# Regrouping the hidden units of eight experts so that one gate pattern serves all blocks of a group

### What does this kernel compute?

```python
logits = tokens @ router_w.T
probs = softmax(logits); rw, re = top_k(probs, 2); rw = rw / rw.sum(-1)
combine = zeros((N, 8)).at[arange(N)[:, None], re].set(rw)
out = tokens
for e in range(8):
    h = gelu(tokens @ w1[e] + b1[e])
    y = h @ w2[e] + b2[e]
    out = out + combine[:, e:e+1] * y
```

### Which lines change?

A block no longer holds one expert: it holds 16 units of each of the eight. The columns of w1a are picked with a stride of eight, and the rows of w2a and b1a are loaded in the matching order, in eight transfers each. One spread matmul per group now fills a bank that serves all eight blocks, and VectorE multiplies two blocks in one instruction. That instruction is issued one pair ahead and stands in front of the small steps of its loop step. TensorE makes the hidden values three blocks ahead instead of two.

```diff
-        pick = sb("pick", [TALL, EXPERTS, P], f16)
+        w1a_units = w1a[:, :, :, :].rearrange("p s e (j m) -> p s (e j) m", j=UNITS)
+        pick = sb("pick", [TALL, P], f16)
...
-                mm = pe.matmul(bank[b][:, :], w1a[:, s, e, :], turned_x(pre, i, g)[:, t, :], start=n == 0, stop=n == 2)
+                mm = pe.matmul(bank[b][:, :], w1a_units[:, s, :, e], turned_x(pre, i, g)[:, t, :], start=n == 0, stop=n == 2)
...
-        def spread_pe(pe, g, e):
-            m = EXPERTS * g + e
-            held(pe, (rows_copied, g + 1), (weighed, m - 1))
-            pe.matmul(bank[SPREAD_BANKS[e % 2]][:, :], pick[:, e, :], gate_rows[:, g % 2, :], start=True, stop=True)\
+        def spread_pe(pe, g):
+            held(pe, (rows_copied, g + 1), (weighed, EXPERTS * (g - 1)))
+            pe.matmul(bank[SPREAD_BANKS[g % 2]][:, :], pick[:, :], gate_rows[:, g % 2, :], start=True, stop=True)\
               .then_inc(spread, 1)
...
-            held(dve, (fired, m + 1), (spread, m + 1))
-            dve.tensor_tensor(hid[e % H_RING], hid[e % H_RING], bank[SPREAD_BANKS[e % 2]][:, :], ALU.mult)\
-               .then_inc(weighed, 1)
+            held(dve, (fired, m + 2), (spread, g + 1))
+            both = hid_ring[:, e:e + 2, :]
+            dve.tensor_tensor(both, both, bank[SPREAD_BANKS[g % 2]][:, :].unsqueeze(1).broadcast_to([P, 2, GW]), ALU.mult)\
+               .then_inc(weighed, 2)
...
-        AHEAD = 2
+        AHEAD = 3
...
         def experts_dve(dve, g):
             for e in range(EXPERTS + 1):
-                if e < EXPERTS:
-                    weigh_dve(dve, g, e)
+                if e == 0:
+                    weigh_dve(dve, g, 0)
+                if e % 2 == 0 and e + 2 < EXPERTS:
+                    weigh_dve(dve, g, e + 2)
...
-                    for dst, name in ((b1a[:, :], "b1a"), (b1b[:, :], "b1b"), (b2b[:, :], "b2b"), (acol[:, :], "acol")):
+                    for dst, name in ((b1b[:, :], "b1b"), (b2b[:, :], "b2b"), (acol[:, :], "acol")):
                         sp.dma_start(dst, a[name]).then_inc(rest_loaded, 16)
+                    for k in range(EXPERTS):
+                        sp.dma_start(b1a[UNITS * k:UNITS * (k + 1), :],
+                                     a["b1a"][:, k:k + 1].rearrange("(j m) o -> j (m o)", j=UNITS),
+                                     allow_slow_non_contiguous=True).then_inc(rest_loaded, 16)
...
-                    sp.dma_start(w2a[:, :, :], a["w2a"]).then_inc(w2a_loaded, 16)
+                    for k in range(EXPERTS):
+                        sp.dma_start(w2a[UNITS * k:UNITS * (k + 1), :, :],
+                                     a["w2a"][:, k, :].rearrange("(j m) d -> j m d", j=UNITS)).then_inc(w2a_loaded, 16)
```

More of the change, by code:

```diff
@@ L19 @@
 EXPERTS = 8
+UNITS = D // EXPERTS
 WSCALE = 64.0
@@ L759, in rows_act @@
         def rows_act(act, i, b):
-            held(act, (terms_turned, i + 1), (spread, EXPERTS * (i - 1)), (mixed_in, EXPERTS * (i - 2) + 1))
+            held(act, (terms_turned, i + 1), (spread, i - 1), (mixed_in, EXPERTS * (i - 2) + 1))
             act.activation(gate_rows[:, i % 2, :], terms_bank(b), ACT.Copy).then_inc(rows_copied, 1)
         def b2_split_act(act):
-            held(act, (rest_loaded, 160))
+            held(act, (rest_loaded, 160 + 16 * (EXPERTS - 1)))
             act.activation(b2_split[:, :], b2a[:, :], ACT.Copy).then_inc(b2_hi, 1)
@@ L850, in mix_pe @@
             if e == 0:
-                held(pe, (rows_copied, g + 1), (b2_lo, 1), (w2a_loaded, 16), (out_added, g - 1))
+                held(pe, (rows_copied, g + 1), (b2_lo, 1), (w2a_loaded, 16 * EXPERTS), (out_added, g - 1))
                 pe.matmul(out_bank[:, :], b2_split[:, :], gate_rows[:, g % 2, :], start=True, stop=False)
@@ L884, in w_a_pe @@
             pe.wait_ge(g_loaded, 64)
-            pe.wait_ge(rest_loaded, 160)
+            pe.wait_ge(rest_loaded, 160 + 16 * (EXPERTS - 1))
             pe.matmul(bank[6][:, 0:2], wT, acol[:, :], start=True, stop=True).then_inc(w_a_ready, 1)
@@ L1036, in attention_pe @@
             hidden_pe(pe, 0, 0, 3)
-            spread_pe(pe, 0, 0)
-            spread_pe(pe, 0, 1)
+            spread_pe(pe, 0)
             turn_back_pe(pe, A, pairs - 1, 1)
@@ L1179, in experts_pe @@
                     mix_pe(pe, g, e)
[L1180 to L1183, removed]
+                if e + 1 == EXPERTS and g < LAST:
+                    spread_pe(pe, g + 1)
                 if g > 0:
@@ L1693, in _ @@
                     gp.wait_ge(terms_made, 5)
-                    gp.tensor_copy(pick[:, :, :], pick_row[:, :].unsqueeze(2).broadcast_to([TALL, EXPERTS, P]))\
+                    gp.tensor_copy(pick[:, :].rearrange("t (e j) -> t e j", j=UNITS),
+                                   pick_row[:, :].unsqueeze(2).broadcast_to([TALL, EXPERTS, UNITS]))\
                       .then_inc(terms_made, 1)
```

### What did one profiled run look like?

The page is one execution under the profiler, slowest core; times in us unless marked ns, Lnnn a source line. Parts: engine busy times, 40 slices in busy tenths (PEclk is TensorE's granted clock), DMA queues, the critical chain, the costliest instruction groups (busy, mean ns, idle before and its releaser), DMA issues.

```text
span 252.1 us, 4878 instructions; the slowest of 8 cores (250.3 to 252.1 us)
## 1 busy us (share of the span) xinstructions
PE 233.2 (92%) x1573; PEld 159.3 (63%) x1573; DVE 196.3 (78%) x619; ACT 155.9 (62%) x274; POOL 123.4 (49%) x173
## 2 busy tenths in 40 slices
PE   2799889999999998999998999999999989799896
PEld 1566548777777776777786754454554525598695
DVE  2779999888989899998977638968479687765544
ACT  3564776557686776777657765634745736873451
POOL 3689999666567799567001341262752360200200
PEclk9999999999999999999999999999999999999999
DMA  6875875464432434590000000000000000000000
GB/s 170 261 265 170 248 200 166 167 251 169 151 127 74 177 143 166 200 303 1 3 0 0 3 1 0 0 3 0 3 3 1 0 0 3 1 0 3 0 3 21
DMA packets 6830, 21.79 MB, mean 86 GB/s; under 512 B 1515, under 2 KB 4246, under 8 KB 4502
## 3 DMA queue, kind: packets, MB, share of 16 engines
q1 hardware_dynamic: 6512, 21.22, 25.6%
q10 hardware_dynamic: 294, 0.26, 0.3%
HBM read 21.35 MB, written 0.13 MB: 85 GB/s over the span
## 4 chain that ended last, share of the span: by engine, by line
PE 70%; DVE 11%; ACT 6%; issue 6%; POOL 3%; DMA 2%; ACTq 1%; DVEq 0%; POOLq 0%
PE bank L579 15%; PE bank L495 12%; PE bank L539 10%; PE bank L854 8%; PE bank L823 5%; PE bank L1525 3%; PE bank L1613 3%; DVE z L516 2%; PE bank L837 2%; PE bank L1588 2%; DMA bias_row<-in_bv 2%; DVE pT L552 2%; ACT z L528 2%; PE bank L232 1%; ACT z L1364 1%
## 5 line engine op out<-in xcount | busy, mean ns | idle before, releaser
L470 POOL TENSOR_SCALAR mask_slot<-slotA 128x256 bf16<-128x256 int32 x56 | 64.8, 1157 | 21.7 <-DVE mx L516 18.5
L557 ACT ACTIVATE pT<-bank 128x512 f16<-128x512 f32 x64 | 38.0, 598 | 29.8 <-PE bank L539 29.5
L579 PE MATMUL bank<-pT,v 128*128 128x256 f16 x384 | 51.4, 273 | 0.0
L552 DVE TENSOR_TENSOR pT<-bank,pT 128x512 f16<-128x512 f32 x64 | 42.9, 686 | 9.3 <-ACT pT L557 8.3
L495 PE MATMUL bank<-xT,tT 128*128 128x512 f16 x192 | 44.3, 380 | 0.0
L539 PE MATMUL bank<-ident,z 128*128 128x128 f32 x256 | 38.4, 274 | 4.0 <-DVE pT L552 3.1
L579 PEld LDWEIGHTS bank<-pT,v 128*128 128x128 f16 x384 | 37.5, 98 | 3.8
L539 PEld LDWEIGHTS bank<-ident,z 128*128 128x128 f32 x256 | 29.7, 140 | 9.9 <-issue 5.1
L516 DVE CUSTOM_DVE_ANT_0 z<-bank,mask_slot 128x512 f32<-128x512 f32 x56 | 35.2, 684 | 0.6
L854 PE MATMUL bank<-hid_ring,w2a 128*128 128x512 f32 x64 | 33.7, 610 | 1.1 <-DVE hid_ring L844 0.9
L830 ACT ACTIVATE hid_ring<-bank,b1a 128x512 f32<-128x512 f32 x32 | 21.9, 688 | 17.6 <-PE bank L823 17.1
(11 more groups left out here) (226 smaller groups left out, 364.9 us busy)
## 6 DMA issues: line engine op xcount, KB each, us to landing
slotA<-in_adj SPq DMA_DIRECT2D x16, 1024.0 KB, 6.2
x<-in_x SPq DMA_DIRECT2D x4, 256.0 KB, 5.4
w1b_raw<-in_w1b SPq DMA_DIRECT2D x1, 1024.0 KB, 9.7
w2b<-in_w2b SPq DMA_DIRECT2D x1, 1024.0 KB, 11.7
raw<-in_w1a SPq DMA_DIRECT2D x1, 512.0 KB, 8.1
w2a<-in_w2a SPq DMA_DIRECT2D x1, 512.0 KB, 7.0
raw<-in_wqkv ACTq DMA_DIRECT2D x1, 192.0 KB, 3.4
raw<-in_wa SPq DMA_DIRECT2D x1, 64.0 KB, 5.3
```

What stands on the lines that cost most here:

```text
L470: return eng.tensor_scalar(mask_of(n)[:, cols], adj_slot[:, n % ADJ_RING, cols], 0.0, MASKED, ALU.is_le, ALU.mult)
L552: eng.tensor_tensor(pT16[:, u // 2, keys, 1, rows], src, pT16[:, u // 2, keys, 0, rows], ALU.subtract).then_inc(A.s[f"spilled{q % 2}"], 1)
L557: eng.activation(pT16[:, u // 2, keys, 0, rows], src, ACT.Copy).then_inc(A.s["spilled_hi"], 1)
L579: mm = pe.matmul(bank[6 + w][:, 0:PAIR * P], v16[:, j, s, :], pT16[:, w, j, t, :], start=j == 0 and n == 0, stop=j == TILES - 1 and n == 2)
```

### What were the times without the change?

| Quantity | Value |
|---|---|
| Time, median of 3 runs | 253.4 us (252.86 to 253.45) |
| Profiled execution: its own time; span of its slowest core | 253.9 us; 252.1 us |
| Granted TensorE clock | 1.00 on every core but one (0.999) |
| Busy share over the span: PE, DVE, ACT, POOL | 92%, 78%, 62%, 49% |
| PE busy in 150-160, 160-170, 170-180, 180-190, 190-200, 200-210 us | 9.81, 10.00, 9.88, 10.00, 9.88, 8.92 us of 10 |
| DVE busy in the same stretches | 7.98, 7.99, 7.39, 7.25, 8.76, 6.33 us of 10 |
| Spread matmuls (line 837) | 32, first at 146.3 us, last at 212.3 us |

### What was expected?

TensorE was taken to set the pace in the first expert stage's four groups. Removed matmuls and added waits summed as -6.2 + 5 + 3 + 1.5, about +3.5 us, giving 256.5 us, range 251.8 to 260.5.

### Faster or slower?

The kernel now needs 6.1% more time.

The changed kernel takes 270.0 us (median of 4 runs, 268.5 to 272.6) beside 253.4 us before: 1.061 times as long, 95% interval 1.057 to 1.066. That ratio is taken from fast runs alone, without the run of 272.6 us, which fell in a slower state. The profiled execution took 270.1 us; the span of its slowest core is 267.9 us, and the mean granted TensorE clock of its eight cores lies between 0.974 and 0.987, where it was 1.00 before.

What follows compares the result with a forecast made beforehand.

Steps and rivals of the forecast that it cites:

- three stalls: First expert stage: 5 us before the gate matmuls, 3 us on the gate rows, some 1.5 us in the last group.
- The main stall: Low half of the next group's turned tokens stands behind the double multiply: near 1.7 us in each of three groups, 5 us.
- the removal: 28 of 32 spread matmuls leave TensorE's path in the first expert stage, 0.22 us each, at most 6.2 us.
- The gate matmuls' wait: High half, activation, double multiply, low half take about 3.3 us against 1.6 us of TensorE work, in three groups.
- The gate rows: Gate steps wait for blocks 6 and 7, delaying the gate rows an estimated 1 us per group, 3 us.
- The last group: Low half before the second layer's scores stands behind blocks 6 and 7: some 1.5 us.
- the 248 us: Faster side: VectorE and activations run further ahead, stalls vanish, removed matmuls count in full; chance of faster 0.2.

### Why was the prediction right in direction and wrong in size?

**The outcome.** Slower was forecast, at 256.5 us with 260.5 as the upper end; 270.0 us was measured against 253.4. The main cause is where the double multiply stands in VectorE's program. It is issued ahead of the small steps and waits there for an activation whose matmuls TensorE issues only in the same loop step. The small steps behind it, on which TensorE's next matmuls depend, come late, and TensorE stalls. With that multiply moved behind the small steps, and nothing else undone, the kernel took 255.0 us: 15.0 of the 16.6 us were gone.

**The step that failed.** The prediction added three stalls, 9.5 us in all, each at its own length, took off 6.2 us for the removed matmuls and came to +3.5 us. The main stall was worked out rightly, but the sum left out the clock, which it put at nothing and which cost about 5 us; it left out waits of the second layer's steps and of the mixing, together 6.3 us; and it took the removal in full, where TensorE's busy time gave 4.0 us. The stage grew by 16.0 us.

**The balance of the stage.** From the windows of the first expert stage, 68.0 us before and 84.0 us after: idle time of TensorE +14.7 us (2.05 to 16.78). Busy time at full clock -4.0 us, by the kernel with the new blocks and the old multiplies, which has the same matmuls and kept a clock of 1.0 (65.97 to 61.99). Busy time added by the low clock +5.2 us (61.99 to 67.23), an estimate, since the multiplies of the two differ. The sum is +16.0 us.

**The gate matmuls' wait: right.** The gate matmuls make the router logits of the next group. Forecast was a chain of high half, activation, double multiply and low half that keeps them 1.7 us each time, 5 us in three groups. The trace shows 1.84 us for one of them and 5.5 us in total; that chain, put at 3.3 us, ran from 170.47 to 173.72 us, and the double multiply, put at 1.2 us without a working, took 1.22.

**The gate rows: too much.** Forecast 3 us, since the gate steps wait for blocks 6 and 7. The turn of the gate terms waited once, 1.2 us, in the first group. In the other two TensorE came to it without waiting, behind its other waits and the slow stretch; whether it would have waited without them is not shown.

**The last group: half seen.** The wait on the low half before the second layer's scores was forecast at 1.5 us and measured at 1.3 us. Not forecast was the wait ahead of it: the turn of the second layer's normed tokens waited 3.8 us for GpSimd, 0.7 us before. Its chain begins with VectorE's add of the mixture's output, and from there to the turn it takes 6.6 us in both kernels (201.31 to 207.88 us before, 213.05 to 219.65 after). The wait grew by 3.1 us from both of its ends. The add came 1.7 us later: 2.35 us after the output's turn had begun (210.70 us) instead of 0.69 (200.62), since it stood behind the double multiply of blocks 2 and 3 and a weight split. And TensorE was ready 1.4 us sooner, 5.2 us after the output's turn instead of 6.6, with three spread matmuls and a wait of 0.38 us for a multiply gone from its way. With the multiply moved behind the small steps of its step 3.3 us of this wait were left, for the same two reasons: the multiply still ran ahead of the add, which started 1.75 us after the output's turn, and TensorE was again ready 5.2 us after it.

**Further waits that were left out.** The low half of the second layer's tokens also came late in the groups before (two waits, together 2.2 us beside the 1.3, none before the change), and the first mixing matmul of the stage waited 1.3 us for a multiply of 1.22 us where it had waited 0.55 us for one of 0.68. All waits of the mixing together went from 0.9 to 1.9 us.

**The clock: the term that was missing.** The prediction counted each stall at its own length. On the slowest core the granted clock fell after the long ones from 2.4 to 1.2 GHz, with TensorE busy at half speed: 0.50 from 176 to 178 us, after 0.22 us of work between 172 and 174. The Trainium skill, "TensorE: Matmul & The Clock Gate", "Part 1: The HAM clock gate", says that the gate passes either half of the clock or all of it, by how busy TensorE has been; the 0.50 and the 1.00 here agree. With extra matmuls put into the four long waits, what TensorE waited for coming as late as before, the kernel took 265.7 us and the clock of every core was 0.993 or more: that is 4.3 of the 16.6 us, with one group's clock still falling. The larger part is the waits themselves.

**The removal: too large a gain.** 28 spread matmuls at 0.22 us, 6.2 us, were taken as path in full. With the new blocks and one spread matmul per group, but the multiplies as before, the kernel took 252.2 us against 253.6 in the runs of the kernel before that were taken with it, 1.4 us less. TensorE's busy time in the stage fell by 4.0 us, why not by 6.2 is not shown, and 2.4 us came back as idle time, with waits of the mixing for the multiply as its largest part. So the 248 us that the prediction gave for the removal in full was not reached even where no single wait was above 0.9 us.

**What did not cost.** The eight-fold loads ran during the first layer, which ended no later. The strided weight loads lasted 144 ns instead of 98, and three hidden matmuls still moved the chain by 0.65 us.

### What carries over to other kernels?

When an instruction is moved ahead on an in-order engine, ask what its last input waits for, and in which step the producer issues that: if it is the same step, everything behind the moved instruction inherits the wait, and where the engine that waits for that work sets the pace, it is paid in full. Moving the instruction behind the small steps, or producing its input one step earlier, are both cures, and both gave back over 13 us here (the second in a single run). Price a stall of TensorE above its own length, since the clock may fall after it, and price removed work by the wait that will end last once it is gone.

### What did the runs show of the hardware that was not expected?

- An idle stretch of under 2 us in an otherwise full stage can be followed by a stretch at 1.2 GHz: on the slowest core of the changed kernel it was in each of the first three groups, after 1.84 us of waiting in the second, for one. The same wait did not always bring it: the other seven cores each kept 1.00 in at least one of these groups, and with the hidden values four blocks ahead four cores kept it through waits of 1.6 and 2.1 us. What decides is not shown. In the kernel with the old multiplies no single wait of the stage was above 0.9 us, and the clock of the profiled execution was 1.0 on all cores.
- Matmuls whose results nobody uses, put into these waits, kept the clock of the slowest core at 1.00 in three of the four groups, and the kernel was 4.3 us faster for 40 more matmuls.
- Weights read with 16 bytes between columns loaded in 144 ns (median) instead of 98. The Trainium skill, "SBUF — State Buffer", "Door 1: The DMA port swizzle", describes lines of 16 bytes and a penalty for an access that goes to a new line each time; the direction agrees, and since the loads overlap the matmuls the time did not show it: three hidden matmuls moved the chain by 0.65 us with either.
- One multiply of 1,024 columns took 1,221 ns, 90% of two of 512 (2 x 678): joining two blocks saves a tenth, and delays whoever waits for the first of them.
